# Dot products as one sum along a turned view, and a softmax on 112 lanes, in a two-layer graph network

**Trace summary.** How to read it: one execution, slowest core, us unless ns; L and a number is a source line. 1 busy time by engine, 2 the same in 40 slices (tenths; PEclk the granted TensorE clock), 3 DMA queues, 4 the chain that set the end, 5 groups by cost and what they waited for, 6 DMA issues and landing times. The chain is left out here.

```text
span 7294.3 us, 193665 instructions
## 1 busy us (share of the span) xinstructions
PE 6538.9 (90%) x43972; PEld 5183.4 (71%) x43973; DVE 6723.7 (92%) x16742; ACT 5206.9 (71%) x16950; POOL 5063.4 (69%) x5222
## 2 busy tenths in 40 slices
PE   5799988999999899888898859998799999999997
PEld 3588888888888888888888859995455555555556
DVE  8799999999999999999999988878799999999996
ACT  6577777777777777777777731117788888888885
POOL 0677777777777777777777739860677777777770
PEclk8899999999999999999999979999899999999999
DMA  8544444444444444444444438766455555555556
GB/s 271 120 109 110 110 109 109 108 109 109 109 109 109 109 109 109 109 109 107 109 109 109 112 96 250 223 181 125 126 143 142 142 142 142 142 142 141 142 139 207
DMA packets 971815, 967.56 MB, mean 133 GB/s; under 512 B 452750, under 2 KB 788750, under 8 KB 971662
## 3 DMA queue, kind: packets, MB, share of 16 engines
q0 software_dynamic: 225792, 385.65, 22.5%
q1 hardware_dynamic: 512032, 346.40, 17.4%
q10 hardware_dynamic: 233936, 234.90, 9.7%
HBM read 677.57 MB, written 288.65 MB: 132 GB/s over the span
## 5 line engine op out<-in xcount | busy, mean ns | idle before, releaser
L742 POOL DMA_INDIRECT e_g_src<-table_src,e_idx x1568 | 1526.8, 974 | 477.5 <-issue 477.5
L742 POOL DMA_INDIRECT e_g_dst<-table_dst,e_idx x1568 | 1512.2, 964 | 477.7 <-issue 424.4
L2013 POOL DMA_INDIRECT f_e<-table,f_src x1568 | 1489.4, 950 | 465.1 <-issue 438.0
L781 PE MATMUL e_ps_t<-ident,e_m 128*128 128x128 f32 (+1 forms) x7840 | 1147.5, 277 | 392.4 <-DVE e_m L1001 392.0
L2072 PE MATMUL f_ps_a<-sums 128*128 128x384 f32 x3936 | 1402.6, 500 | 1.5 <-DVE sums L2172 1.5
L781 PEld LDWEIGHTS e_ps_t<-ident,e_m 128*128 128x128 f32 (+1 forms) x7840 | 868.2, 140 | 513.0 <-issue 474.2
L2072 PEld LDWEIGHTS f_ps_a<-sums 128*128 128x128 f32 x3936 | 709.3, 190 | 503.6 <-issue 95.8
L874 ACT ACTIVATE e_m1t<-e_ps_t 128x512 f32<-128x512 f32 (+1 forms) x1176 | 693.2, 595 | 319.0 <-PE e_ps_t L781 194.4
L807 PE MATMUL e_ps_v<-e_w_v,e_m1t 128*128 128x64 f32 x3136 | 650.4, 289 | 0.0
L838 PE MATMUL e_ps_h<-e_w_h,e_m2t 96*128 96x96 f32 x3136 | 648.9, 289 | 0.0
L837 PEld LDWEIGHTS e_ps_h<-e_w_h,e_m2t 128*128 128x128 f32 x3136 | 506.9, 191 | 189.0 <-issue 188.7
(11 more groups left out here) (268 smaller groups left out, 16127.6 us busy)
## 6 DMA issues: line engine op xcount, KB each, us to landing
edge_values<-e_h ACTq DMA_DIRECT2D x392, 330.0 KB
r_h<-edge_values SPq DMA_DIRECT2D x196, 660.0 KB, 4.0
sums<-sums ACTq DMA_DIRECT2D x492, 192.0 KB
e_g_src<-table_src,e_idx POOLq DMA_INDIRECT x1568
e_g_dst<-table_dst,e_idx POOLq DMA_INDIRECT x1568
f_e<-table,f_src POOLq DMA_INDIRECT x1568
f_rbf<-basis SPq DMA_DIRECT2D x492, 48.0 KB
basis<-t_part SPq DMA_DIRECT2D x42, 448.0 KB, 3.1
```

Of the source, the lines that this page charges most:

```text
L742: pool.indirect_dma_start(out=into[:, r, t, :], out_offset=None, in_=table, in_offset=bass.IndirectOffsetOnAxis(ap=idx[:, r, c:c + 1], axi ...
L781: last = nc.tensor.transpose(ps_t[bank][0:channels, t * P:(t + 1) * P], rows(t), ident[:])
L2013: pool.indirect_dma_start(out=rows_of_units[:, (place * RING + r) * T + t, :], out_offset=None, in_=table, in_offset=bass.IndirectOffsetOn ...
```

**Starting point.**

- time, median of three runs: 7296.13 us (7294.93 to 7297.51)
- profiled execution: its time / its span: 7296.1 us / 7294.3 us
- busy PE / VectorE / ScalarE / GpSimd: 6538.9 / 6723.7 / 5206.9 / 5063.4 us
- product `vy` of the first pass, first and last start: 244.3 and 4214.0 us
- VectorE idle ahead of the first message sums (L1002), in all: 58.5 us, of it 55.9 for the gather of target rows
- softmax on VectorE, from the cast of the targets to the end of the last centring: 4243.14 to 4319.14 us
- first instruction of VectorE behind softmax: 4324.00 us

**Task.**

```python
msg_s = (s_n @ Ws_src)[src] + (s_n @ Ws_dst)[dst]
msg_v = einsum('ncx,cd->ndx', v_n, Wv_src)[src] + einsum('ncx,cd->ndx', v_n, Wv_dst)[dst]
# first product: dot product of the 32 vectors of an edge with its harmonic y1
out_s = concat([w_ss * s * y0, w_vv0 * (einsum('eci,ei->ec', v, y1) / SQRT3)])
...
a = sum(leaky(m1_s @ W_alpha) * alpha_dot)                  # (edges, 4 heads)
amax = segment_max(a, dst)
ex = exp(a - amax[dst])
alpha = ex / (segment_sum(ex, dst)[dst] + 1e-16)
...
m2_s, m2_v = _cg_tp(val_s, val_v, y0, y1, ...)              # second product, with a dot product too
agg = segment_sum(alpha * h, dst)
```

**Modification.** A dot product becomes one `tensor_reduce` along the innermost axis of a view of `vy` in which the three components are innermost; it writes the sum at once, and a temporary tile and one place in each group's count of instructions go. On the second product the order of dot and cross product within the message sums is changed. Softmax uses 14 tiles on a lane, so 112 lanes of 1792 edges (the padded number of edges stays 200,704), with a last chunk of two tiles instead of four. The marks are no longer made by a comparison and a multiplication with -1e38: the targets are cast with a factor 1e38 / nodes, and a mark is the difference of neighbours, a value of zero within a target and of at least one scaled unit below zero at a change.

```diff
-SEG_TILES = 16
+SEG_TILES = 14
+OUTSIDE = -2.2e38
...
-            def dot_of_two(u):
+            def dot(u):
                 dve.wait_ge(first, u * FIRST + VY)
-                add(dsum[:], vy[:, :, 0, :], vy[:, :, 1, :]).then_inc(first, 1)
-
-            def dot_of_three(u):
-                dve.wait_ge(first, u * FIRST + DOT2)
-                add(dsum[:], dsum[:], vy[:, :, 2, :]).then_inc(first, 1)
+                nc.vector.tensor_reduce(dsum[:], vy[:].rearrange("p t x c -> p t c x"), AX, ALU.add).then_inc(first, 1)
...
-            def second_dot_of_two(w):
-                if present(w):
-                    dve.wait_ge(second, w * SECOND + VY_2)
-                    add(dsum2[:], vy2[:, :, 0, :], vy2[:, :, 1, :]).then_inc(second, 1)
...
-            def second_dot_of_three(w):
+            def second_dot(w):
                 if present(w):
-                    dve.wait_ge(second, w * SECOND + DOT2_2)
-                    add(m2[:, :, 6 * CV:7 * CV], dsum2[:], vy2[:, :, 2, :]).then_inc(second, 1)
+                    nc.vector.tensor_reduce(m2[:, :, 6 * CV:7 * CV], vy2[:].rearrange("p t x c -> p t c x"), AX,
+                                            ALU.add).then_inc(second, 1)
...
                 message(u, r, i)
-                second_dot_of_two(w)
+                second_cross_of_two(w)
                 message_of_tile(r, 1)
-                second_cross_of_two(w)
+                second_dot(w)
                 message_of_tile(r, 2)
-                second_dot_of_three(w)
+                second_cross_of_third(w)
                 message_of_tile(r, 3)
-                second_cross_of_third(w)
                 products_with_y(u)
-                dot_of_two(u)
+                dot(u)
                 heads_with_y(x, rx)
-                dot_of_three(u)
                 cross_of_two(u)
...
             def mark_breaks(side):
-                then(nc.vector.tensor_tensor(breaks[side][:], dst[:, 1:edges_on + 1],
-                                             dst[:, 2 * side:2 * side + edges_on], ALU.not_equal))
-                then(nc.vector.tensor_scalar(breaks[side][:], breaks[side][:], -FAR, None, ALU.mult))
+                then(nc.vector.tensor_tensor(breaks[side][:], dst[:, side:side + edges_on],
+                                             dst[:, side + 1:side + 1 + edges_on], ALU.subtract))
...
-                k = d.up(nc.vector.tensor_scalar(breaks[side][:], dst[:, 1:edges_on + 1], dst[:, outer:outer + 1], -FAR,
-                                                 ALU.not_equal, ALU.mult))
+                k = d.up(nc.vector.tensor_scalar(breaks[side][:], dst[:, 1:edges_on + 1], dst[:, outer:outer + 1],
+                                                 1.0 if side else -1.0, ALU.subtract, ALU.mult))
...
-            then(nc.vector.tensor_copy(dst[:], dst_i[:]))
+            then(nc.vector.tensor_scalar(dst[:], dst_i[:], FAR / nodes, None, ALU.mult))
```

More of the change, by code:

```diff
@@ L599, in edges @@
         vy2 = sb("vy2", [P, T, 3, CV])
-        dsum2 = sb("dsum2", [P, T, CV])
         d12 = sb("d12", [P, T, 2, 3, CV])
@@ L644, in edges @@
         scaled_v = sem("scaled_v")
-        FIRST, SECOND, THIRD = 14, 9, 2
-        MSG, VY, TURNED, DOT2, DOT3, CROSS3, DONE_S = 4, 5, 6, 7, 8, 10, 12
-        MIXED, SUMMED, GV, VY_2, TURNED_2, DOT2_2 = 1, 2, 3, 4, 5, 6
+        FIRST, SECOND, THIRD = 13, 8, 2
+        MSG, VY, TURNED, DOT, CROSS3, DONE_S = 4, 5, 6, 7, 9, 11
+        MIXED, SUMMED, GV, VY_2, TURNED_2 = 1, 2, 3, 4, 5
         msg_v = msg[:, :, CS:D].rearrange("p t (x c) -> p t x c", x=3)
@@ L1039, in scalars_by_weights @@
                 mult(both_s, bc(msg[:, :, 0:CS], 2, 2), of_s).then_inc(first, 1)
-                dve.wait_ge(first, u * FIRST + DOT3)
+                dve.wait_ge(first, u * FIRST + DOT)
                 mult(m1[:, :, CS:MID], dsum[:], radial_w[:, :, W_VV0:W_VV0 + CV]).then_inc(first, 1)
@@ L1154, in _ @@
             gated_with_y(v)
-            second_dot_of_two(v)
             second_cross_of_two(v)
-            second_dot_of_three(v)
+            second_dot(v)
             second_cross_of_third(v)
@@ L1164, in _, with softmax @@
             dve.wait_ge(third, groups * THIRD)
-def softmax(nc, dst_i, windows_in, logits, ident, sums):
+def softmax(nc, dst_i, windows_in, logits, ident, sums, nodes):
     tiles = logits.shape[1]
@@ L1199, in softmax @@
         block = ctx.enter_context(nc.Block())
-        C4 = SEG_TILES // 4
-        AHEAD_SCANNED, BEFORE_MARKED, BEFORE_CARRIED = 3 + HEADS, 6 + HEADS, 12 + HEADS
-        AFTER_MARKED, AFTER_CARRIED = 15 + 2 * HEADS, 19 + 2 * HEADS
+        WIDTHS = [min(4, SEG_TILES - c) for c in range(0, SEG_TILES, 4)]
+        C4 = len(WIDTHS)
+        AHEAD_SCANNED, BEFORE_MARKED, BEFORE_CARRIED = 2 + HEADS, 5 + HEADS, 10 + HEADS
+        AFTER_MARKED, AFTER_CARRIED = 13 + 2 * HEADS, 17 + 2 * HEADS
         CENTRED = [AFTER_CARRIED + n for n in (4, 6, 9, 12)]
@@ L1206, in _ @@
         def _(pool):
-            pool.wait_ge(own, 3)
+            pool.wait_ge(own, 2)
             nc.gpsimd.memset(sums[:], 0.0).then_inc(cleared, 1)
@@ L1216, in _ @@
                     pe.wait_ge(taken, n - IN + 1)
-                for j in range(4):
+                for j in range(WIDTHS[c4]):
                     last = nc.tensor.transpose(ps_in[n % IN][0:parts, j * P:(j + 1) * P],
@@ L1245, in _ @@
                 act.wait_ge(turned, n + 1)
-                nc.scalar.activation(rows[:, hd, c4 * 512:(c4 + 1) * 512], ps_in[n % IN][0:parts, :],
+                size = WIDTHS[c4] * P
+                nc.scalar.activation(rows[:, hd, c4 * 512:c4 * 512 + size], ps_in[n % IN][0:parts, 0:size],
                                      ACT.Copy).then_inc(taken, 1)
@@ L1250, in _ @@
                 act.wait_ge(back, n + 1)
-                nc.scalar.activation(by_tile[:, c4 * 4:c4 * 4 + 4, :, hd],
-                                     ps_out[n % 2][:].rearrange("p (c q) -> p c q", c=4)[:, :, 0:parts],
+                nc.scalar.activation(by_tile[:, c4 * 4:c4 * 4 + WIDTHS[c4], :, hd],
+                                     ps_out[n % 2][:].rearrange("p (c q) -> p c q", c=4)[:, 0:WIDTHS[c4], 0:parts],
                                      ACT.Exp).then_inc(expd, 1)
@@ L1272, in scan @@
                     out, step, fed = best[:, hd, ::-1], breaks[1][:, ::-1], best[:, hd, ::-1]
-                d.up(nc.vector.tensor_tensor_scan(out=out, data0=step, data1=fed, initial=-FAR,
+                d.up(nc.vector.tensor_tensor_scan(out=out, data0=step, data1=fed, initial=OUTSIDE,
                                                   op0=ALU.add, op1=ALU.max))
@@ L1291, in carry @@
                 outside = 0 if side == 0 else parts
-                d.up(nc.vector.memset(carried[:, side, outside:outside + 1], -FAR))
+                d.up(nc.vector.memset(carried[:, side, outside:outside + 1], OUTSIDE))
                 dve.wait_ge(own, d.n)
@@ L1298, in carry @@
                     out, last, broke = (a[:, ::-1] for a in (carried[:, side, 0:parts], last, broke))
-                d.up(nc.vector.tensor_tensor_scan(out=out, data0=broke, data1=last, initial=-FAR,
+                d.up(nc.vector.tensor_tensor_scan(out=out, data0=broke, data1=last, initial=OUTSIDE,
                                                   op0=ALU.add, op1=ALU.max))
@@ L2459, in message_passing @@
                   dst_windows, dst_i, windows_in)
-            softmax(nc, dst_i, windows_in, logits, ident, sums0)
+            softmax(nc, dst_i, windows_in, logits, ident, sums0, padded)
             reduce_values(nc, h, unit_row, b128, until_row, block_row, dst_tiles, logits, sums0, blocks, iota)
```

**After the run.** New time over old: 1.0033, so close to no change.

The changed kernel takes 7320.7 us (median of 11 runs, 7316.8 to 7325.9) against 7297.5 us for the kernel before (median of 11, 7292.0 to 7299.7): a ratio of 1.0033, 95% interval 1.0024 to 1.0043, so 0.33% slower. The profiled execution took 7325.4 us, its span is 7323.7 us.

The account below looks back on a forecast made before the run. It took GpSimd's gathers and VectorE as nearly level in the first pass, and VectorE as setting softmax. From 7296 us, softmax took 10.5 and freed gathers 3, giving 7282.5 us; it expected 7282, in 7266 to 7306.

Parts of the forecast that it names:

- GpSimd and VectorE are nearly level in the first pass: First pass over the edges: GpSimd 10.19 us a group without long pauses, VectorE about 10.04, so a VectorE saving gains nothing.
- two sums instead of four additions cost VectorE 0.13 us a group: First pass: each sum 0.47 us against 0.40 for two additions; the extra fills the slack, 0 us, give or take 10.
- VectorE works 10.04 us of each group and has 0.15 us of slack: First pass: VectorE waits only 58.5 us for gathered rows, 0.15 us a group, and works the rest of GpSimd's 10.19.
- a few us come back, as gathers are held by short additions that go: First pass: if short SBUF additions hold the longer gathers, taking away four gives time back, counted as -3 us.
- softmax saves about 10.5 us: Softmax on VectorE: shorter scans 4.3 us, some fourteen other passes 3.8, marks' multiplication (1.23 a side) partly; about -10.5 us.
- The slower case, 7344 us: First pass: a strided sum holds VectorE about 0.55 us or more, 0.15 us a group beyond the slack, +59 us.

**Why the prediction was wrong.**

It said 7282 us within 7266 to 7306, the likeliest outcome a gain of about 0.2%; measured was 7320.7 us, a loss of 0.33%. **The main cause: the change added 0.32 us to each of VectorE's 392 rounds in the first pass (10.23 us where the undisturbed round was 9.91), of which the slack took 0.20.** The mean group went from 10.153 to 10.275 us, 47 us over the pass; the shorter softmax gave back 9 to 11, and the stages behind it, of unchanged code, took 8 us less in the profiles (29 us longer in all there, 23 by the medians). That last part is unexplained.

- *That GpSimd and VectorE are nearly level in the first pass, with little slack.* Right, for VectorE's wait for gathers went from 58.5 us to 0.1. But the reason given, that GpSimd never pauses longer than 0.3 us, shows nothing: after the change, with VectorE the slower engine, it does not pause longer either, and its gathers and pauses add up to VectorE's 10.27 us.
- *That two sums instead of four additions cost VectorE 0.13 us a group.* This is the step that failed, in two terms. First, a sum occupies 0.50 us and not 0.47: its elements lie 128 bytes apart, and with neighbouring elements, the same instructions otherwise, its duration fell from 0.586 to 0.546 us and the kernel took 7294.6 us (beside it the kernel before took 7327.2). The 0.47 was read from a reduction of contiguous elements, and for such it was right: with neighbouring elements a sum occupied 0.46. Two sums cost 0.20 us a group more than the four additions (10.11 against 9.91 us with the old place of the cross product). Second, the order was not priced. With one instruction fewer among the message sums, the product `vy` came right behind the fourth sum that it reads: 0.35 us from start to start, where the sum and an independent instruction took 0.44 together and the latter's 0.20 us is now spent elsewhere. With that instruction alone moved back, the changed kernel took 7289.5 us, 0.55% under the kernel before timed beside it, where unaltered it was 0.33% over (on another chip), and its round was 10.11 us.
- *That VectorE works 10.04 us of each group and has 0.15 us of slack.* The work is too high and the slack too small. The 10.19 us were GpSimd's times divided by the groups, where the starts of `vy` give a round of 10.15. And idle time understates what a wait costs, since it is counted only from the end of the previous instruction, whose last 0.08 us the next one otherwise overlaps. In these rows of the kernel before the step is 1.48 us, at its shortest 0.86, so 0.62 is lost where 0.53 is listed:

```profile
1561.18 0.95 DVE L1001 TENSOR_TENSOR e_d<-e_gv,e_ps_v 128x768 f32<-128x768 f32 x1
1562.66 0.32 DVE L1002 TENSOR_TENSOR e_msg<-e_g_src,e_g_dst 128x160 f32<-128x160 f32 x1 [0.53 <-DMA e_g_dst<-table_dst,e_idx]
```

From 500 to 4000 us the steps ahead of the first message sums lost 67 us, 0.19 a group, where 50.5 are listed. The undisturbed round is 9.91 us, one in four 10.04. This error hid a part of the other: slack of 0.20, work of 0.32.

- *That a few us come back, as gathers are held by short additions that go.* Long gathers do go with them: in the kernel before each of 109 gathers over 1.0 us met such an addition or subtraction, and 23% of the others. The gain was not seen: with VectorE the slower engine and never waiting for a gather, stretched ones cost nothing.
- *That softmax saves about 10.5 us.* Right: 9.2 us between the profiles, and with the new softmax alone the kernel took 0.15% less, 8 to 11 us.
- *The slower case, 7344 us, from a sum that occupies its whole 0.55 us.* The right place, but a reduction overlaps the next instruction as others do (0.586 us long, a step of 0.50), and over a third of the added work came from the order (0.12 of 0.32 us), which it did not hold. That its 0.3 us beyond the kernel before comes near the 0.32 is luck.

What was missing most is that less work on VectorE would have been no better. With the new softmax, the additions kept and only one pair exchanged, so that its round grew from 9.91 to 10.05 us, the kernel took 7263.5 us against 7318.9; with one useless addition of 0.14 us a group the kernel before took 7254.9 us against 7293.7. In its first pass the kernel before loses time because VectorE is a little faster than GpSimd's 10.00 us (between the profiles of that last pair, 24 us of the gain lay there, and 17 in the unchanged stages behind, unexplained); the change lifted its round past that point by 0.23 us. Not settled is the second pass, whose unchanged code took 15 us less after the change and from 1983 to 2008 us over all profiles. Not shown either is how stretched gathers and VectorE's additions hold each other; that the two slide against each other rests on the spread of the rounds and on the one addition that evened them.

**What to carry to other kernels.**

Price an instruction from a row with the same access pattern, and the order from starts and not durations: removing one instruction can take the filler from between a writer and its reader, and here this cost over half as much as the longer instruction itself. An engine that never pauses need not be the one that sets the pace: here GpSimd filled the longer round with longer gathers. Where two engines are level, take the slack from undisturbed rounds (the shortest, again and again in the timeline) and look at their spread; here even rounds went with one engine holding the pace, uneven ones with the two in each other's way. Where rounds are uneven, a small change of an engine's length can move the time against its sign, as VectorE's did here.

**What the runs showed of the hardware.**

- More work can be faster. An addition of 128x64 per group, 0.14 us on the busiest engine, made the kernel 0.53% faster (0.36 to 0.69%), as rounds of 9.91 to 11.12 us became rounds of 10.05 to 10.20.
- A gather issued by GpSimd takes 0.95 us and was stretched, in the stretch shown to 1.34, when it met VectorE additions or subtractions with both operands in SBUF. While VectorE had the longer round, 10.23 us for 10.00, GpSimd's pauses stayed at 0.30 us and its gathers became longer instead, the second of a group to 1.13 us in the rows shown. Such additions took 0.37 us for 0.32 in some rounds of the kernel with the filler moved back.
- Where an instruction reads the result of the one just ahead of it, the step between them was 0.35 us for a message sum of 128x160, and 0.23 with an independent instruction next. An independent one between the two, 0.20 us long in steps, hid that.
- A reduction to groups of three whose elements lie 128 bytes apart took 586 ns, of neighbouring elements 546 ns, both for 384 elements in and 128 out. The Trainium skill, "VectorE: DVE Perf Modes", section "Rules for kernel authors", calls `tensor_reduce` the slowest VectorE operation; with neighbouring elements it is no slower here than a product over 384 elements, 553 ns.
